# Pass 0 of a fused layernorm, linear attention and gated ternary FFN: order of the first loads, the absolute sums and the transposes

**Profiler page.** How to read it: one execution, slowest core, us unless ns; L and a number is a source line. 1 busy time by engine, 2 the same in 40 slices (tenths; PEclk the granted TensorE clock), 3 DMA queues, 4 the chain that set the end, 5 groups by cost and what they waited for, 6 DMA issues and landing times.

```text
span 2518.0 us, 40025 instructions; the slowest of 8 cores (2491.1 to 2518.0 us)
## 1 busy us (share of the span) xinstructions
PE 2449.3 (97%) x13258; PEld 1185.9 (47%) x13258; DVE 1378.6 (55%) x2446; ACT 874.0 (35%) x1512; POOL 246.2 (10%) x452
## 2 busy tenths in 40 slices
PE   4989999998999999999999999999999999999998
PEld 2435555444444555544444455554444455554443
DVE  5227888645531576765542377765652166775333
ACT  3236666413300555532210255552210045552100
POOL 0100000111110000012110000001111100001110
PEclk9999999999999999999999999999999999999987
DMA  8896555666654433259984533238994443324641
GB/s 210 191 240 137 141 152 162 164 198 180 164 119 76 89 68 68 68 144 219 221 185 76 102 60 66 68 83 219 227 210 104 89 87 62 64 67 110 174 127 50
DMA packets 125223, 329.85 MB, mean 131 GB/s; under 512 B 45152, under 2 KB 45152, under 8 KB 116832
## 3 DMA queue, kind: packets, MB, share of 16 engines
q0 software_dynamic: 56320, 201.36, 38.3%
q1 hardware_dynamic: 67840, 125.85, 16.8%
q10 hardware_dynamic: 864, 0.10, 0.0%
HBM read 411.14 MB, written 41.94 MB: 180 GB/s over the span
## 4 chain that ended last, share of the span: by engine, by line
PE 89%; DMA 6%; DVE 2%; ACT 1%; issue 1%; POOL 0%; DVEq 0%; ACTq 0%; SPq 0%; POOLq 0%
PE pj L904 47%; PE pj L918 34%; DMA stg<-w_f 3%; DMA ring<-w_v 1%; PE po L968 1%; PE px L932 1%; PE po L971 1%; PE pa L939 1%; PE px L948 1%; PE px L958 1%; DVE bst L633 1%; DMA y<-xy 1%; DVE xn L648 1%; ACT stg L537 0%; PE pj L999 0%
## 5 line engine op out<-in xcount | busy, mean ns | idle before, releaser
L904 PE MATMUL pj<-ring,big 128*128 128x512 bf16 x6144 | 1359.3, 384 | 14.5 <-DMA ring<-w_v 13.2
L904 PEld LDWEIGHTS pj<-ring,big 128*128 128x128 bf16 x6144 | 605.1, 99 | 751.6 <-issue 86.1
L918 PE MATMUL pj<-big,ring 128*128 128x512 bf16 x4096 | 925.5, 380 | 5.1 <-ACT er L491 5.1
L918 PEld LDWEIGHTS pj<-big,ring 128*128 128x128 bf16 x4096 | 391.1, 98 | 438.1 <-issue 11.9
L658 DVE TENSOR_TENSOR big<-pj,brow 128x512 bf16<-128x512 f32 x128 | 88.6, 692 | 350.7 <-PE pj L904 350.7
L798 DVE SCALAR_TENSOR_TENSOR tf<-pj,r,c_b 128x512 f32<-128x512 f32 x128 | 95.0, 748 | 176.3 <-PE pj L904 171.5
L532 ACT ACTIVATE sg<-tf 128x512 bf16<-128x512 f32 x128 | 79.9, 630 | 278.3 <-DVE tf L798 277.9
L699 DVE TENSOR_TENSOR_SCAN cum<-kh,kc 128x512 f32<-128x512 bf16 x128 | 163.2, 1275 | 0.0
L489 ACT ACTIVATE ee<-pj,bk 128x512 f32<-128x512 f32 x128 | 88.1, 688 | 208.6 <-PE pj L918 208.6
L420 POOL DMA_DIRECT2D ring<-w_qk x128 | 67.9, 548 | 923.3 <-PE pj L918 553.9
L489 ACT ACTIVATE ee<-pj,bq 128x512 f32<-128x512 f32 x128 | 88.1, 688 | 194.6 <-PE pj L918 191.2
(11 more groups left out here) (79 smaller groups left out, 1768.4 us busy)
## 6 DMA issues: line engine op xcount, KB each, us to landing
ring<-w_qk POOLq DMA_DIRECT2D x128, 512.0 KB, 11.0
ring<-w_v POOLq DMA_DIRECT2D x64, 512.0 KB, 12.0
stg<-w_f SPq DMA_DIRECT2D x32, 1024.0 KB, 7.4
ring<-wscf POOLq DMA_DIRECT2D x64, 512.0 KB, 7.1
ring<-w_o POOLq DMA_DIRECT2D x64, 512.0 KB, 11.0
xy<-x SPq DMA_DIRECT2D x128, 256.0 KB, 4.7
y<-xy POOLq DMA_DIRECT2D x128, 256.0 KB, 7.1
xln<-x SPq DMA_DIRECT2D x28, 1024.0 KB, 8.2
```

The source lines that it names most:

```text
L904: last = tensor.matmul(bank[:, :], src(k, m), ring[c % 3][:, k * 512:(k + 1) * 512], start=(k == 0), stop=(k == NT - 1))
L918: last = tensor.matmul(bank[:, :], ring[c % 3][:, base + k * 256:base + k * 256 + 128], x[:, k * T + tok:k * T + tok + 512], start=(k == 0 ...
```

**Starting point.**

- measured time, median of 3: 2506.52 us (2503.09 to 2506.61)
- profiled execution: 2519.94 us, span of its slowest core (core 3) 2518.0 us
- spans of the eight cores: 2491.1 to 2518.0 us
- busy share: TensorE, VectorE, ScalarE: 97%, 55%, 35%
- TensorE busy, first 15 us; 15 to 25; 25 to 35; 35 to 45 us: 0.00; 4.93; 2.53; 5.03 us
- DMA, 0 to 15; 15 to 25; 25 to 35; 35 to 45; 45 to 60 us: 226; 229; 233; 257; 177 GB/s
- TensorE busy and granted clock, 150 to 200 us: 42.75 us, 0.93
- the same, 500 to 600 us: 91.52 us, 0.97
- the same, 600 to 700 us: 90.47 us, 0.98
- 16 matmuls of a group, back to back, in the chain that ended last: 3.45 us
- last eviction of the first eight groups starts: 76.54 us

**Reference program.**

```python
xn = layernorm(x)                         # x: (8, 4096, 2048)
q, k, v = xn@Wq+bq, xn@Wk+bk, xn@Wv+bv    # 16 heads of 128
qf, kf = elu(q)+1, elu(k)+1
# causal linear attention in chunks of 128 tokens, running state kv
out = (inter + intra) / (z_inter + z_intra + 1e-6)
s = out@Wo + bo
xn2 = layernorm(xn) * ln_w + ln_b
scale = mean(abs(W))                      # over the whole 2048x2048 W
Wq = clip(round(W / scale), -1, 1)
y = x + s * silu(xn2 @ Wq)
```

**Modification.** The first weight chunk is issued without a wait, the second when five token tiles are normalised instead of three. The x tiles 2 and 3 are issued when the second and third quarter of the first chunk have landed. In the first groups the statistics of tile i+4 and the normalising of tile i+3 stand ahead of eviction i (before: i+3 and i+2); the transposes of tile i+1 stand inside group i, before its matmul 8 (i = 0) or 4 (else), instead of ahead of group i. The absolute sums take eight pieces from group 16 on in the v phase and eight in the q/k phase (before: twelve from group 12 on, and four); the scale and the ternary half pieces come eight slots later. The transposes and copies of the tiles of pass 1 stand three groups after the statistics instead of two. ScalarE loads its table for Ln with a dummy activation ahead of the first tile, and the semaphore for the normalising is given before the second reciprocal root is computed.

```diff
--- before.py
+++ after.py
@@ -33,12 +33,12 @@
 LAST_SLOT = 68
 
 
-SCALE_SLOT = 10
+SCALE_SLOT = 18
 
 
 def tern_slot(hb):
 
-    return 13 + 2 * hb
+    return 21 + 2 * hb
 
 
 TERN_AT = {tern_slot(hb): hb for hb in range(32)}
@@ -47,7 +47,7 @@
 
 
 def abs_step(a):
-    return 12 + (5 * a) // 3 if a < 12 else QK0 + 2 * (a - 12) + 1
+    return 16 + 2 * a if a < 8 else QK0 + 2 * (a - 8) + 1
 
 
 ABS_AT = {abs_step(a): a for a in range(16)}
@@ -158,6 +158,7 @@
         eps_at = sb("eps_at", [128, 1], F32)
         wstat = sb("wstat", [128, 16], F32)
         wsum = sb("wsum", [128, 1], F32)
+        first_ln = sb("first_ln", [128, 1], F32)
         thr = sb("thr", [128, 2], F32)
 
 
@@ -241,6 +242,7 @@
         s_s0 = sem("s0")
         s_s13 = sem("s13")
         s_r = sem("r")
+        s_r2 = sem("r2")
 
         s_vseq = sem("vseq")
         s_vini = sem("vini")
@@ -352,8 +354,8 @@
 
             def ternary(i):
                 t = i - QK0
-                if i == 10:
-                    sync.wait_ge(s_mm, 9)
+                if i == 13:
+                    sync.wait_ge(s_mm, 12)
                     load_piece(0)
                     load_piece(1)
                 if i - 1 in ABS_AT:
@@ -365,10 +367,14 @@
                     if b < 14:
                         load_piece(b + 18)
 
+
+
             load_first(0)
             load_first(1)
             load_bias(0, 0)
+            sync.wait_ge(s_w[0][1], 16)
             load_first(2)
+            sync.wait_ge(s_w[0][2], 16)
             load_first(3)
             load_bias(0, 1)
             for m in range(4, MT):
@@ -430,9 +436,8 @@
                     out=y_out[g * 128:(g + 1) * 128, n * 512:(n + 1) * 512],
                     in_=xy[k % 4][:, :]).then_inc(s_ys[k % 4], 16)
 
-            gpsimd.wait_ge(s_x[0], 16)
             load_chunk(0)
-            gpsimd.wait_ge(s_xn, 3)
+            gpsimd.wait_ge(s_xn, 5)
             load_chunk(1)
             gpsimd.wait_ge(s_mm, 6)
             load_chunk(2)
@@ -468,13 +473,14 @@
                 scalar.wait_ge(s_bn, g + 1)
                 chained(scalar.activation(lst[i][:, 0:1], mv[i][:, 1:2], AF.Ln,
                                           bias=eps_ln[:, :]))
-                scalar.activation(lst[i][:, 1:2], lst[i][:, 0:1], AF.Exp, scale=-0.5)
+                scalar.activation(lst[i][:, 1:2], lst[i][:, 0:1], AF.Exp, scale=-0.5
+                                  ).then_inc(s_r, 1)
                 chained(scalar.activation(lst[i][:, 2:3], lst[i][:, 0:1], AF.Exp,
                                           scale=-1.0))
                 chained(scalar.activation(lst[i][:, 3:4], mv[i][:, 1:2], AF.Ln,
                                           bias=eps_ln[:, :], scale=lst[i][:, 2:3]))
                 scalar.activation(r2[:, r2c:r2c + 1], lst[i][:, 3:4], AF.Exp,
-                                  scale=-0.5).then_inc(s_r, 1)
+                                  scale=-0.5).then_inc(s_r2, 1)
 
             def evict_qk(p, t):
                 h, r = divmod(t, 4)
@@ -586,11 +592,14 @@
             scalar.dma_start(out=lnw[:, :], in_=lnw_in[:, :]).then_inc(s_ini, 16)
             scalar.dma_start(out=lnb[:, :], in_=lnb_in[:, :]).then_inc(s_ini, 16)
             scalar.wait_ge(s_vini, 1)
+
+            scalar.activation(first_ln[:, :], eps_ln[:, :], AF.Ln)
             ln_rs(0)
-            ln_rs(1)
             for m in range(MT):
                 copy_x(m)
-                if m + 2 < MT:
+                if m <= 2:
+                    ln_rs(m + 1)
+                if 2 <= m < MT - 2:
                     ln_rs(m + 2)
             scalar.wait_ge(s_ini, INI_ALL)
             for p in range(NP):
@@ -608,8 +617,8 @@
                         ternary(i)
                     if i in LN_AT[p]:
                         ln_rs(LN_AT[p][i])
-                    if i - 2 in LN_AT[p] and p == 0:
-                        copy_x(LN_AT[p][i - 2])
+                    if i - 3 in LN_AT[p] and p == 0:
+                        copy_x(LN_AT[p][i - 3])
 
         @block.vector
         def _(vector):
@@ -633,6 +642,8 @@
                     last = vector.bn_stats(bst[i][:, j * 6:(j + 1) * 6],
                                            xs[:, j * 512:(j + 1) * 512])
                 chained(last)
+                if g >= 2:
+                    vector.wait_ge(s_r2, g - 1)
                 vector.bn_aggr(mv[i][:, :], bst[i][:, :]).then_inc(s_bn, 1)
 
             def ln_apply(g):
@@ -794,6 +805,8 @@
                     vector.wait_ge(s_silu, j - 1)
                 if p == 0 and m == 0:
                     vector.wait_ge(s_cb, n + 1)
+                if n == 0 and m == 0:
+                    vector.wait_ge(s_r2, (p + 1) * MT)
                 r2c = (p % 2) * MT + m
                 vector.scalar_tensor_tensor(
                     tf[j % 2][:, :], pj[PLACE["g", p * NG + i] % 4][:, :], r2[:, r2c:r2c + 1],
@@ -831,13 +844,15 @@
             ln_stats(1)
             ln_apply(1)
             ln_stats(2)
+            ln_apply(2)
+            ln_stats(3)
             for p in range(NP):
                 for i in range(NG):
                     t = i - QK0
+                    if p == 0 and i + 4 < MT:
+                        ln_stats(i + 4)
                     if p == 0 and i + 3 < MT:
-                        ln_stats(i + 3)
-                    if p == 0 and i + 2 < MT:
-                        ln_apply(i + 2)
+                        ln_apply(i + 3)
                     if p == 0 and i == QK0:
                         vector.wait_ge(s_ini, INI_ALL)
                         split_lnb()
@@ -899,6 +914,8 @@
 
                 bank = take_bank(("g", p * NG + i))
                 for k in range(NT):
+                    if p == 0 and i + 1 < MT and k == (8 if i == 0 else 4):
+                        transpose_x(i + 1)
                     if i % 8 == 0 and k % 4 == 0:
                         wait_chunk(c, k // 4)
                     last = tensor.matmul(
@@ -1037,8 +1054,6 @@
                     c = p * NCHUNK + i // 8
                     if i < MT:
                         if p == 0:
-                            if i + 1 < MT:
-                                transpose_x(i + 1)
                             tensor.wait_ge(s_xc, i + 1)
                         elif p == 1:
                             tensor.wait_ge(s_xc, MT + i + 1)
@@ -1061,8 +1076,8 @@
                         attention(p, t)
                     if p == 0:
                         ternary(t)
-                        if i - 2 in LN_AT[p]:
-                            transpose_x(LN_AT[p][i - 2])
+                        if i - 3 in LN_AT[p]:
+                            transpose_x(LN_AT[p][i - 3])
 
     return nc
```

**Forecast.** The prediction took TensorE to bound the kernel, idle in three places of pass 0. Savings of 4 + 8 + 18 = 30 us off 2506.5 gave 2477 us, range 2465 to 2491.

**Effect.** The edit saved 1.1% of the run time.

The kernel after takes 0.9892 of the time of the kernel before (95% interval 0.9868 to 0.9916), from 2475.9 and 2479.05 us against a median of 2504.81 us: 27 us less, or about 2478 us. The profiled execution took 2475.9 us.

The account below looks back on a forecast made before the run.

Parts of the forecast that it names:

- All three mechanisms: Three places in pass 0 where TensorE stands idle, each shortened by the change: 4, 8 and 18 us.
- Transposes of the next pass: Late pass 0: moving them one group later removes TensorE's 16.7 us of waits at eight tiles and the slow clock; 18 us.
- The argument that one group of 3.45 us covers waits of up to 3.5 us: At the eight transposes in pass 0: a move by one group covers each wait, the longest 3.5 us.
- The fear that VectorE had used the pauses to catch up: At the transposes in pass 0: VectorE loses the pause in which it caught up, so 1 or 2 us may stay.
- Start: First matmul groups of pass 0: quarters first and chunk 1 held back bring tile 7 perhaps 4 us sooner; about 4 us.
- Absolute sums: First q group: eight pieces instead of twelve ahead of ScalarE's eviction remove TensorE's bank stall and slow clock; about 8 us.
- The way to end slower: q/k phase: eight pieces each 4 us late block ScalarE's evictions, costing 32 us plus 6; 2515 us, chance of slower 0.02.

**Why the prediction was right, and where its terms were off.**

The forecast was 30 us less, 2477 us; measured were 27 us less. The main cause is that TensorE's eight waits for the normalised tile went: that part alone made the old kernel 15 us faster, 19.8 us on its median core (the median of the eight cores' spans). All three mechanisms were right, but that the sum came so close is partly luck, because two errors of opposite sign met: the gains on a typical core were larger than forecast (37 us on the median core), and waits were missing that fall on some cores, one of which sets the time.

- **Transposes of the next pass: 18 us forecast. This is the main cause.** TensorE waited at all eight for the normalised tile, 16.7 us in all, and ran the group behind the longest wait in 5.30 us instead of 3.45. With only these transposes and copies moved one group on, the old kernel's median core gained 19.8 us and its time went to 0.9940, 15 us; with only them put back, the new kernel's median core lost 16.2 us and its slowest about 10.5 us. In the new kernel the waits came back with 11.6 us and not 16.7, since VectorE gets ScalarE's reciprocal root earlier (5.9 us of waits for it instead of 10.6), a part of the change that the forecast left out. The argument that one group of 3.45 us covers waits of up to 3.5 us held: after the change none of the eight is left on core 3, and over all cores one of 2.2 us. The fear that VectorE had used the pauses to catch up did not come true; no wait at the banks took their place while DMA was on time.
- **Start: 4 us forecast, 7 us on the median core.** The mechanism was as argued. On core 3 the first group's last weight quarter came 9.5 us sooner and only 3.2 us of that reached group 7, since the arrival of the x tiles, and the statistics of tile m+4 standing ahead of the normalising of tile m+3, set the pace. I had sized it from that core; the others gained more (the last v group was evicted at 150.6 to 154.2 us, against 157.6 to 159.7 where the clock was full before). The new kernel with the absolute sums put back is 6.8 us below the old one with the transposes alone, and these two differ by the start and the earlier semaphore for the normalising. No run changed the start alone.
- **Absolute sums: 8 us forecast; 6 to 10 us on the median core, between nothing and 7 on the slowest.** The stall at the first q groups went, as said; on core 3 the eighth piece was read at 153.4 us, where the forecast had about 150. The step that was missing: the same part moves the ternary work and its loads eight slots later, into the first groups of the output projection, where 1 MB pieces of W now compete with a weight chunk of 4 MB, the tiles of y and the residual tiles of x. VectorE takes its work in order and waits 10.4 and 12.3 us for a tile of x on two cores, all four banks fill, and TensorE waits 9.2 and 11.0 us there. Alone on the old kernel, this part made the time 1.0005 (0.9974 to 1.0035) although its median core was 6 us faster. Halving the bytes of the last eight pieces, with everything else as it was, left no such wait above 1.0 us near 500 us on any core of the traced run, but the times (2470.8 to 2488.0 us against 2475.9 and 2479.05) and the median core (2463.3 against 2462.3 us) did not fall with it; issuing the x tiles first only moved the wait, and issuing the y stores from another engine made it worse.
- **The slowest core.** I added up savings of one core and took them off the maximum of eight. The gap between the measured time and the median core was 7 to 10 us before and 15 us after. In the traced run of the new kernel the two slowest cores are the two that waited 9.2 and 11.0 us near 500 us. But the gap does not need that wait: it was 15 us with the transposes alone moved, 20 with the absolute sums put back and 21 with the last pieces halved. Late x tiles also come in the output projection of passes 1 and 2, on one core or another (8.4, 12.2 and 12.9 us in the traces of three variants). Why the gap grew with every version of the change is open. Which core is late follows its neighbour: of cores 0 and 1, 2 and 3, 4 and 5, 6 and 7 the one that issued its weight chunk later moved less in the 20 us behind it in 34 of the 36 pairs of nine traces, and in the new kernel it is the one that waited, 1.6 to 11.0 us, near 500 us.
- **The way to end slower** (pieces late in the q/k phase, blocking ScalarE's evictions) did not happen: from 157 to 500 us core 3 waited only 0.5 us in all, though the DMA engines were busy 0.88 of the time until 200 us.

**What to carry to other kernels.**

Look for a wait that repeats at every instance of one operation and is no longer than a step of the pipeline: moving the consumer one step on removed 16.7 us of such waits here, and the slow matmuls behind them too. When work is put off to take a stall away, follow its loads as well: ask which transfers they will meet where they land, and what stands in program order behind the tile that comes late. With eight cores and the slowest as the metric, a saving that every core has need not count in full: read the spans of all cores, before and after, and not only those of the slowest (37 us on the median core were 27 in the time).

**What the hardware showed that I had not expected.**

- In the same 20 us of the same program (460 to 480 us, kernel after) the cores' DMA engines moved 139 to 252 GB/s, at a busy share of 0.74 to 1.03; the four slowest cores there are the ones that waited more than 1 us near 500 us. Each is the later one of its pair of neighbours (0 and 1, 2 and 3, 4 and 5, 6 and 7): in the 20 us behind its own weight chunk it moved 148 to 154 GB/s, its neighbour 213 to 219.
- A 256 KB tile of x issued 0.4 us behind a 1 MB piece landed 13.8 us later, against a median of 5.2 us; with the y stores on another engine's queue it was 14.5 us.
- A stop of TensorE costs more than its length: after the wait of 9.24 us, 32 matmuls took 9.70 us instead of 6.9, the first of them at a granted clock of 0.50, and between 500 and 520 us the granted clock was 0.74 on core 3 and 0.66 on core 1, where core 5 had 1.00. By the Trainium skill, "TensorE: Matmul & The Clock Gate", Part 1, the default state is throttled and activity releases it; the trace agrees.
